# Residuals and output biases summed on TensorE in PSUM, and an inner layer two steps further behind, in a macaron block of MoE, gated recurrence and MoE

## The diff under test

In the outer layer's two read-outs TensorE first multiplies the residual y0 by a scaled identity (each_row) and the bias by a matrix with one row (row_0), both f32, into the PSUM tile, and then adds the f16 products with the states. VectorE's statistics and ScalarE's normalisation read that PSUM tile at full height in both halves; so that the second half's products cover all 128 rows, they run twice, over two overlapping stretches of the state buffer with zeros between them. At the join TensorE adds the state products, the tile acc_a, the tile y1 and the bias in the same way, and ScalarE copies the sum out. VectorE's steps y, biased, saved and x are gone; the tile y1 is a ScalarE copy now. acc_a has three buffers, y0 has two, and y0b, y1b and x1 are gone. LAG grows from 44 to 46, the tables have other numbers, and the plan's counts of passes and nanoseconds are changed.

```diff
-LAG = PART + 12
+LAG = PART + 14
 RING = 2 * STEPS
+OUTER_RING = RING + 2 * PART
...
-PASSES = dict(turned=1.2, project_v=2, project_u=2, project_b=0.6, read_out=1.6, logits=0.5)
-VECTOR_NS = dict(stats_x=210, moments_x=110, normed=250, y=220, stats_y=210, moments_y=110, x=220, stats=210,
+PASSES = dict(turned=1.2, project_v=2, project_u=2, project_b=0.6, read_out=1.6, residual=3, logits=0.5)
+VECTOR_NS = dict(stats_x=210, moments_x=110, normed=250, stats_y=210, moments_y=110, stats=210,
                  moments=110, low=210, top_logit=90, total=90, inv_total=90, top_probs=90, top_index=180,
-                 inv_pair=80, inverse=230, biased=200, saved=200)
+                 inv_pair=80, inverse=230)
 MULTIPLY_NS, GATHER_NS = 200, 275
-INNER_PASSES = dict(turned=1.8, project_v=1.8, project_u=1.8, project_b=0.6, read_out=1.8)
+INNER_PASSES = dict(turned=1.2, project_v=1.8, project_u=1.8, project_b=0.6, read_out=2.4, residual=2)
...
-AT_IN1 = dict(stats_x=3, moments_x=4, rstd_y=5, rstd_x=7, normed=8, turned=10, affine=13, project_v=16, y=16,
-              project_b=18, project_u=18, biased=20, gate_tanh=22, gate0=26, inverse0=28, gate1=36, saved=69,
-              inverse1=54, inverse2=72, inverse3=91)
+AT_IN1 = dict(stats_x=2, moments_x=3, rstd_y=4, rstd_x=6, normed=7, turned=9, affine=10, project_v=14,
+              project_b=15, project_u=15, y=15, gate_tanh=18, gate0=23, gate1=26, inverse0=28, inverse1=57,
+              inverse2=84, inverse3=91)
 AT_IN2 = (
-    dict(read_out=95, y=95, stats_y=96, moments_y=97, rstd_y=98, normed=105, turned=107, affine=109,
-            project_v=111, project_b=112, project_u=112, gate_tanh=114, gate0=115, inverse0=116, inverse1=135),
-    dict(read_out=159, y=159, biased=160, stats_y=161, moments_y=162, rstd_y=163, normed=169, turned=172,
-            affine=173, project_v=175, project_b=177, project_u=177, gate_tanh=178, gate0=179, inverse0=180,
-            inverse1=186))
-AT_JOIN = dict(read_out=119, x=121)
+    dict(residual=93, read_out=95, stats_y=97, moments_y=98, rstd_y=99, normed=104, turned=106, affine=110,
+            project_v=112, project_b=113, project_u=113, gate_tanh=114, gate0=116, inverse0=117, inverse1=147),
+    dict(read_out=159, residual=159, stats_y=161, moments_y=162, rstd_y=163, y=164, normed=169, turned=171,
+            affine=174, project_v=176, project_b=177, project_u=177, gate_tanh=179, gate0=181, inverse0=182,
+            inverse1=190))
+AT_JOIN = dict(read_out=123, residual=123, x=126)
 AT_FFN = dict(
-    a=dict(stats=37, moments=42, rstd=43, normed=53, turned=55, high=56, full=57, logits=61, logits_copied=67,
-           top_logit=84, exps=85, low=87, total=98, inv_total=101, probs=102, top_probs=105, pair=106,
-           top_index=112, inv_pair=117, mix=118),
-    b=dict(stats=122, moments=125, rstd=126, normed=134, turned=137, high=138, full=139, logits=144, low=145,
-           logits_copied=149, top_logit=152, exps=153, total=162, inv_total=166, probs=167, top_probs=169,
-           pair=170, top_index=173, inv_pair=175, mix=176))
+    a=dict(stats=38, moments=41, rstd=42, normed=48, turned=57, high=60, full=64, logits=70, logits_copied=81,
+           top_logit=83, exps=84, low=88, total=95, inv_total=107, probs=108, top_probs=111, pair=112,
+           top_index=114, inv_pair=118, mix=119),
+    b=dict(stats=127, moments=128, rstd=129, normed=135, turned=138, high=140, full=141, logits=145,
+           logits_copied=148, low=148, top_logit=151, exps=152, total=160, inv_total=162, probs=163,
+           top_probs=171, pair=172, top_index=172, inv_pair=177, mix=178))
 IN1 = dict(
-    dve=["stats_x", "moments_x", "normed", "biased", "inverse0", "inverse1", "saved", "inverse2", "inverse3"],
+    dve=["stats_x", "moments_x", "normed", *(f"inverse{n}" for n in range(PIECES))],
     pool=["var_y", "rstd_y", "eps_x", "rstd_x", "shift"],
     pe=["turned", "projected"],
     act=["affine", "y", "gate_tanh", "gate0", "gate1"])
 IN2 = [dict(
-    dve=["y", *(["biased"] if part == PARTS - 1 else []), "stats_y", "moments_y",
-         *(f"inverse{n}" for n in range(PIECES // PARTS))],
+    dve=["stats_y", "moments_y", *(f"inverse{n}" for n in range(PIECES // PARTS))],
     pool=["eps_y", "rstd_y", "shift"],
     pe=["read_out", "turned", "projected"],
-    act=["normed", "affine", "gate_tanh", "gate0"]) for part in range(PARTS)]
-JOIN = dict(dve=["x"], pool=[], pe=["read_out"], act=[])
+    act=[*(["y"] if part == PARTS - 1 else []), "normed", "affine", "gate_tanh", "gate0"]) for part in range(PARTS)]
+JOIN = dict(dve=[], pool=[], pe=["read_out"], act=["x"])
...
         def place(g, l):
-            return (l * RING + (g - l * LAG) % RING) * STATE
+            if l:
+                return (OUTER_RING + (g - LAG) % RING) * STATE
+            tile, t = divmod(g, STEPS)
+            half = (PARTS + 1) * (tile % 2) + (2 if t >= PART else 0)
+            return (half * PART + t % PART) * STATE
...
+                for tile in range(2):
+                    gap = place(tile * STEPS, 0) + PART * STATE
+                    pool.memset(hist[:, gap:gap + PART * STATE], 0.0).then_inc(consts_pool, 1)
...
+                pool.memset(row_0[:], 0.0).then_inc(consts_pool, 1)
+                pool.tensor_scalar(each_row[:], ident[:], Z_SCALE, None, ALU.mult).then_inc(consts_pool, 1)
+                pool.wait_ge(consts_pool, TOKEN_CONSTS - 1)
+                pool.memset(row_0[0:1, :], Z_SCALE).then_inc(consts_pool, 1)
...
                 if l == 0 and k == at["y"]:
                     act.wait_ge(stg.sem["pool"], stg.past(win, "pool", "shift", d))
-                    act.activation(y0[:], acc_a[q][:], ACT.Identity, scale=rs["x"][:, 0:1], bias=shift[:, 0:1])\
+                    act.wait_ge(in2[-1].sem["pe"], in2[-1].past(win, "pe", "read_out", d - 2))
+                    act.activation(y0[q][:], acc_a[win.tile(d) % 3][:], ACT.Identity, scale=rs["x"][:, 0:1], bias=shift[:, 0:1])\
+                       .then_inc(stg.sem["act"], 1)
+                if l == 1 and part == PARTS - 1 and k == at["y"]:
+                    act.wait_ge(stg.sem["dve"], stg.past(win, "dve", "stats_y", d))
+                    act.wait_ge(join.sem["pe"], join.past(win, "pe", "read_out", d - 1))
+                    act.activation(y1[:], bank[:, 2 * TOK:3 * TOK], ACT.Copy, scale=1.0 / Z_SCALE)\
                        .then_inc(stg.sem["act"], 1)
                 if l == 1 and k == at["normed"]:
                     act.wait_ge(stg.sem["pool"], stg.past(win, "pool", "shift", d))
-                    act.activation(xn[1][tokens, :], y1[tokens, :], ACT.Identity, scale=rs["y1"][tokens, 0:1],
-                                   bias=sh["y1"][tokens, 0:1]).then_inc(stg.sem["act"], 1)
+                    act.activation(xn[1][:], bank[:, 2 * TOK:3 * TOK], ACT.Identity, scale=rs["y1"][:, 0:1], bias=sh["y1"][:, 0:1])\
+                       .then_inc(stg.sem["act"], 1)
...
+            def join_x(win, k, d):
+
+                if k == AT_JOIN["x"]:
+                    col, i = column("b", win.tile(d) - 2)
+                    act.wait_ge(join.sem["pe"], join.past(win, "pe", "read_out", d))
+                    if win.tile(d) >= 2:
+                        act.wait_ge(acc_done[col], FFNS * i + 1)
+                    act.activation(x2[win.parity(d)][:], zb[1][1][:, 2 * TOK:3 * TOK], ACT.Copy,
+                                   scale=1.0 / Z_SCALE).then_inc(join.sem["act"], 1)
...
-                if k == at["biased"]:
-                    if win.static == 0:
-                        dve.wait_ge(small_loaded, 16 * SMALL_LOADS)
-                    dve.wait_ge(in1.sem["act"], in1.past(win, "act", "y", d))
-                    dve.tensor_tensor(y0b[win.parity(d)][:], y0[:], bo[:, 0, :], ALU.add).then_inc(in1.sem["dve"], 1)
-                if k == at["saved"]:
-                    dve.wait_ge(in2[-1].sem["dve"], in2[-1].past(win, "dve", "biased", d - 2))
-                    dve.tensor_tensor(x1[win.parity(d)][:], acc_a[win.parity(d)][:], bo[:, 1, :], ALU.add)\
-                       .then_inc(in1.sem["dve"], 1)
                 gate(win, in1, at, 0, k, d)
             def in_2(win, part, k, d):
-                stg, at, r = in2[part], AT_IN2[part], rows_of(part)
-                if k == at["y"]:
+                stg, at = in2[part], AT_IN2[part]
+                if k == at["stats_y"]:
                     dve.wait_ge(stg.sem["pe"], stg.past(win, "pe", "read_out", d))
-                    dve.wait_ge(in1.sem["dve"], in1.past(win, "dve", "biased", d))
-                    dve.scalar_tensor_tensor(out=y1[r, :], in0=zb[1][part][r, 2 * TOK:3 * TOK],
-                                             scalar=1.0 / Z_SCALE, in1=y0b[win.parity(d)][r, :],
-                                             op0=ALU.mult, op1=ALU.add).then_inc(stg.sem["dve"], 1)
-                if part == PARTS - 1 and k == at["biased"]:
-                    for p in range(PARTS):
```

(102 more changed lines are left out.)

28 lines of the change are left out of this document (13 added, 15 removed).

## The program it belongs to

```python
def _layer(x, g, b, W_in, b_in, W_h, b_h, W_out, b_out):      # recurrent, two of them
    x_n = layernorm(x) * g + b
    uv = einsum('btd,ed->bte', x_n, W_in) + b_in
    u, v = halves of uv, time first
    def step(h, uv_t):
        u_t, v_t = uv_t
        gate = sigmoid(u_t)
        cand = tanh(v_t + h @ W_h.T + b_h)
        h_new = gate * cand + (1.0 - gate) * h
        return h_new, h_new @ W_out.T + b_out
    ys = scan(step, 0, (u, v))
    return x + ys

def _ffn(x, gw, uw, dw):                       # 8 routed experts (top 2) and a shared one, 352 wide
    return silu(x @ gw.T) * (x @ uw.T) @ dw.T

x = x + 0.5 * moe(layernorm(x))
x = x + recurrent_1(recurrent_0(layernorm(x)))
x = x + 0.5 * moe(layernorm(x))
```

## Where the time went without the edit

| | before |
|---|---|
| time, median of 3 runs | 931.47 us |
| time of the profiled execution | 931.0 us |
| its span | 929.2 us |
| TensorE busy | 884.6 us (95%) |
| TensorE weight loads busy | 736.7 us (79%) |
| VectorE busy | 785.3 us (85%) |
| ScalarE busy | 537.5 us (58%) |
| GpSimd busy | 242.5 us (26%) |
| mean granted clock of TensorE, share of full | 0.976 |
| expert products gate and up, three forms (L1204) | 422.2, 275.9 us |
| down products (L1228) | 353.3 us |
| scan (L1071) | 321.1 us, 2,048 times |

### One profiled run, no edit

The page is one execution under the profiler, slowest core; times in us unless marked ns, Lnnn a source line. Parts: engine busy times, 40 slices in busy tenths (PEclk is TensorE's granted clock), DMA queues, the critical chain, the costliest instruction groups (busy, mean ns, idle before and its releaser), DMA issues.

```text
span 929.2 us, 35091 instructions
## 1 busy us (share of the span) xinstructions
PE 884.6 (95%) x11640; PEld 736.7 (79%) x11640; DVE 785.3 (85%) x4962; ACT 537.5 (58%) x2919; POOL 242.5 (26%) x630
## 2 busy tenths in 40 slices
PE   5789999999999999999999999999999999799998
PEld 4667888888888787888888887878888888688787
DVE  4677888899998999899999999999989998788655
ACT  5334656566666666575656666665756565555433
POOL 4222124132322232231423232322323131210201
PEclk9889999999999999999999999999999999689899
DMA  8100000000000000000000000000000000000000
GB/s 229 32 4 2 6 2 4 4 3 2 9 2 8 3 7 3 2 9 2 9 2 9 2 9 3 8 2 5 6 3 8 3 6 2 5 2 3 7 2 7
DMA packets 12580, 10.13 MB, mean 11 GB/s; under 512 B 2064, under 2 KB 11632, under 8 KB 12400
## 3 DMA queue, kind: packets, MB, share of 16 engines
q1 hardware_dynamic: 12400, 7.89, 3.1%
HBM read 6.84 MB, written 1.05 MB: 8 GB/s over the span
## 4 chain that ended last, share of the span: by engine, by line
PE 83%; DVE 8%; issue 4%; ACT 2%; POOL 1%; DMA 0%; DVEq 0%; SPq 0%; ACTq 0%
PE gu L1204 33%; PE dn L1228 23%; PE zb L1250 22%; DVE hist L1071 5%; ACT feed L835 2%; PE zb L1130 1%; PE zb L1151 1%; DVE feed L1102 1%; PE zb L1133 1%; PE zb L1124 1%; DVE hidden L1022 1%; PE zb L1166 0%; DVE y L944 0%; PE zb L1161 0%; POOL rt_exps_a L682 0%
## 5 line engine op out<-in xcount | busy, mean ns | idle before, releaser
L835 ACT ACTIVATE feed<-zb 128x4 f32<-128x4 f32 x2048 | 286.3, 177 | 317.8 <-PE zb L1250 294.3
L1204 PE MATMUL gu<-xs,w_hi 128*128 128x256 f16 (+3 forms) x2052 | 422.2, 272 | 5.8 <-DVE w_lo L1013 4.0
L1071 DVE TENSOR_TENSOR_SCAN hist<-coef,feed 128x24 f16<-128x24 f32 x2048 | 321.1, 195 | 70.5 <-ACT feed L835 36.7
L1250 PEld LDWEIGHTS zb<-hist,wh_hi 128*128 128x128 f16 x4096 | 257.0, 96 | 145.0 <-DVE hist L1071 91.1
L1250 PE MATMUL zb<-hist,wh_hi 128*128 128x2 f16 x4096 | 342.8, 170 | 22.8 <-DVE hist L1071 18.8
L1228 PE MATMUL dn<-wd,hidden 128*128 128x128 f32 x1890 | 353.3, 288 | 0.2
L1204 PE MATMUL gu<-xs,w_lo 128*128 128x256 f16 (+3 forms) x1026 | 275.9, 271 | 0.0
L1250 PE MATMUL zb<-hist,wh_lo 128*128 128x2 f16 x2048 | 273.7, 164 | 0.0
L1228 PEld LDWEIGHTS dn<-wd,hidden 128*128 128x128 f32 x1890 | 269.9, 192 | 3.3 <-DVE hidden L1022 0.6
L1022 DVE SCALAR_TENSOR_TENSOR hidden<-gu,silu 128x128 f32<-128x128 f32 (+1 forms) x864 | 238.1, 276 | 20.6 <-ACT silu L841 15.0
L1102 DVE TENSOR_TENSOR feed<-hist 128x16 f32<-128x16 f16 (+1 forms) x1067 | 187.7, 176 | 30.4 <-DVE hist L1071 4.1
(11 more groups left out here) (130 smaller groups left out, 663.5 us busy)
## 6 DMA issues: line engine op xcount, KB each, us to landing
w<-expert_gate SPq DMA_DIRECT2D x3, 352.0 KB, 6.2
w<-expert_up SPq DMA_DIRECT2D x3, 352.0 KB, 7.1
x<-x SPq DMA_DIRECT2D x32, 32.0 KB, 2.1
wd<-expert_down SPq DMA_DIRECT2D x4, 256.0 KB, 6.4
out<-acc_b SPq DMA_DIRECT2D x32, 32.0 KB, 1.8
wd<-expert_down SPq DMA_DIRECT2D x2, 192.0 KB, 7.4
w<-expert_gate SPq DMA_DIRECT2D x2, 176.0 KB, 6.8
w<-expert_up SPq DMA_DIRECT2D x2, 176.0 KB, 6.4
```

The lines of the kernel that those rows point to most:

```text
L835: act.activation(c_slots, z.unsqueeze(2).to_broadcast([P, SEQS, 2]), ACT.Tanh, scale=1.0 / Z_SCALE).then_inc(c_ready[l], 1)
L1071: dve.tensor_tensor_scan(out=hist[:, place(g, l):place(g, l) + STATE], data0=at_step(coef[l][d % 2], t), data1=feed[g % 2][:, l].rearrange ...
L1204: mm = pe.matmul(dst, part[g][:, r], src[:, low, c], start=(g == 0 and p == 0), stop=(p == last), skip_group_check=True)
L1250: mm = pe.matmul(z, wh16[w][:, l, :], hist[:, place(g - 1, l) + slot:place(g - 1, l) + STATE:SLOTS], start=False, stop=(n == 2), skip_grou ...
```

## Measured

New time over old: 1.0034, so close to no change.

The changed kernel takes 934.12 us (median of 8 runs, 932.66 to 935.42) beside 930.75 us for the kernel before (median of 8, 929.61 to 931.99): a ratio of 1.0034, with a 95% interval of 1.0025 to 1.0044. It is slower by 3 us.

What follows compares the result with a forecast made beforehand. The kernel was seen as a chain of 1,068 recurrent steps (slots), long where TensorE or VectorE gets too much. 931.5 - 10 + 16 + 1.6 = 939, less 3 for better placement: 936 us, 8 times in 10 between 917 and 953.

Steps and rivals of the forecast that it cites:

- the cost on TensorE: Seven f32 products and three more f16 ones per tile hold TensorE 1.7 us; 60% charged, 1.0 us a tile, 16 us.
- the gain from VectorE: Six operations per tile removed (two y, two biased, saved, x), 1.7 us; a third credited, 0.6 us a tile, 10 us.
- the lag: Two more steps of lag add two slots (recurrent steps) at the end of the kernel, 1.6 us.
- the stretch: 635 us of the kernel's middle, 0.80 us a slot; neither TensorE nor VectorE full everywhere, overloaded slots are long.
- the clock as granted in full: TensorE's clock was taken as already granted in full, so nothing comes back there.
- the y that was looked at: One VectorE y in an ordinary slot of the middle, used to price the six removed operations near 0.28 us each.
- ScalarE has room: ScalarE takes over two of VectorE's six removed operations and was said to have room for them.
- the 3 us of better placement: A lighter VectorE lets multiplies and gathers be placed better across the kernel, taken as 3 us back.

## Afterwards

### Why the prediction was right, and where it was not

The forecast was 936 us, slower, and the kernel took 934.12 us beside 930.75 us. The direction and the size were right. Of the terms, the cost on TensorE was near, the gain from VectorE was put higher than the operations alone brought, a gain of the read-out was missed, and the lag had the wrong sign.

**The main cause.** The f32 products on TensorE cost more than the savings measured beside them. With these products alone left out the kernel took 919.67 us, which is 12.6 us below the changed one by the ratios to the kernel before (0.9898 and 1.0034). Against them stand VectorE's six operations (put back, they cost 6.3 us) and the full-height weights of the first read-out (at half height again, 3.4 us). That leaves 2.9 us. The longer lag, with the join moved along, brought 3.0 us. The kernel is still 3 us slower, so some 3 us more of cost come with the new arithmetic, and no run separated them. Each of these figures is good to about 2 us only.

**Where it shows.** In the middle tiles the two sides balance: the 64 slots of a tile take 50.74 us after the change and 50.83 us before, and up to outer step 895 the changed kernel is 1.5 us faster. It loses 4.2 us behind that step. There the granted clock of TensorE is at the lower of its two levels for some 31 us in either kernel, successive f32 products stand 0.43 us apart in place of 0.22 us, and three slots that hold them took 2.01, 1.84 and 1.76 us; without the products they took 0.75, 0.83 and 0.75 us. Of the 4.2 us, 1.3 us come with the lag: the inner layer by itself at the end has two more slots, and with the lag and the join moved alone that stretch grew by so much.

**How much is the arithmetic.** That depends on the tables. With the lag of 46 steps and each arithmetic with its own tables, the old one takes 0.9968 of the time before and the new one 1.0034: 6.1 us. With the new tables in both it is nothing (1.0032 and 1.0034), with the old tables in both 14 us (0.9968 and 1.0118). Of the 6.1 us only 0.4 us lie in outer steps 0 to 895 (712.4 and 712.8 us); 2.5 us lie in the last two tiles, 1.0 in the inner layer alone, 1.6 after the last step and 1.3 before the first, where kernels that are alike there differ by 1 us (6.8 us in all between the two traces). What beside the f32 products makes up that share, the second set of state products and the shifted plan among it, was not separated.

**What bounds the stretch.** It was said that neither TensorE nor VectorE is full everywhere and that slots with too much of either are long. Right: 23 to 29 of the 64 slots of a tile stand at 0.74 or 0.75 us in every kernel, and edits of one slot's work moved that slot and left most others within 0.03 us.

**The products on TensorE.** The forecast charged 1.0 us a tile (16 us) for f32 and f16 products together, 60% of the time that they were taken to hold TensorE, with the slots of the second half and of the join overfilled because the plan counts an f32 product as one pass though a down product counts two. In the middle tiles the f32 products cost 0.69 us each tile, 12.6 us in all. Right in kind, and sharper than said: the join's three and the second half's two cost 0.40 and 0.30 us, because in those slots TensorE has nothing else left that could be moved away, and the first half's two cost 0.02 us. That the slots are overfilled was tried too: with the second half's products one slot earlier, its slot fell from 1.05 to 0.82 us and the slot before did not grow. (That kernel as a whole was 11.4 us slower, since at the join the same move only shifted the long slot by one and delayed statistics that the recurrence then waited for.) The forecast also took the clock as granted in full and priced every tile alike. That holds up to step 895, not for the last two tiles and what follows.

**The operations taken from VectorE.** A third of 1.7 us a tile was credited, 10 us, since the y that was looked at stood in an ordinary slot. Put back beside the new work they cost 6.3 us. But the y of the second half, with y1b and the statistics behind it, stood ahead of three scans, and those three slots shrank from 2.92 to 2.37 us. With the operations put back they grew to 2.50 us only, for the statistics did not have to follow y again. The other 0.42 us of each tile, 6.7 us over 16 tiles by estimate, may be a gain of that shorter chain or of the shifted plan; no run shows which, so whether 10 us was too much stays open.

**What was missed.** The forecast saw of the full-height read-outs only the second half's additional products, as a cost. In the first half the full height is a gain: a load of 128 state columns took 0.14 us and one of 64 columns 0.2 us, and the slot of that read-out went from 1.11 to 0.78 us; 64 columns put back alone brought it to 1.06 us and the kernel to 936.34 us.

**The lag.** Two more slots at the end were charged, 1.6 us. They are there: with the lag alone, the time of the inner layer by itself at the end grew from 33.3 to 34.6 us. But that kernel, in which the join also moves along by four half slots, took 927.13 us beside 930.09 us, 3.0 us less. About 1 us of that goes with the granted clock (0.978 beside 0.976 on average). The step that failed is that the lag costs only and gives nothing: with the inner layer's steps and the join at other places of the window the plan deals the expert products otherwise, and two long slots of each tile (0.84 and 0.87 us) fell to 0.74 and 0.76 us. Over the middle tile that is 0.12 us, since other slots grew, and 1.9 us over outer steps 0 to 895. Whether the later steps, the join's place or the new dealing brings this was not separated.

**The tables.** The forecast took 3 us back for multiplies and gathers that a lighter VectorE lets the plan place better; no run tried that by itself, and the new tables had no term. With the old arithmetic the new tables cost 6 us (from 927.13 to 933.26 us, each beside its own runs of the kernel before), 2.8 us of it in outer steps 0 to 895; the mean granted clock was lower as well, 0.975 for 0.978. With the new arithmetic the old tables cost 7.8 us. Each set fits its own arithmetic: in the new one with the old tables, an expert silu, the tanh and the gate of the inner layer stood between two recurrent tanhs, and that slot took 1.08 us in place of 0.74; the same three stood there, with the same 1.08 us, in the kernel with the lag back at 44. A table's worth is not a term that can be added. It was also said that ScalarE has room. On average it has (58% busy), in such a slot it has none.

So the agreement of the sum is in part chance. Against the forecast the f32 products cost 3.4 us less (12.6 for 16), the first read-out gave 3.4 us, and the lag with the join gave 3.0 us where 1.6 us was charged, all of which make the kernel faster than forecast; VectorE's operations alone brought 4 us less, the 3 us of better placement is not shown, and some 3 us of the new arithmetic's cost are in no term. Still open is whether the lag is worth the same under the new arithmetic: the run with 44 steps there took 938.68 us, but its largest loss, 0.34 us in one slot of each tile, came where a tanh and a gate had to share a slot.

### What to carry to other kernels

Where a short recurrent chain sets the pace, ask of a piece of work not how long it is but what else its slot can give up: three f32 products in a slot with nothing movable cost 0.40 us, two in an ordinary slot 0.02 us. Try the parts of a change apart, and those that look like a price as well: the lag with the join moved along made the kernel 3 us faster, and that was buried under the rest of the change. Do not judge by the middle alone: there the changed kernel was even with the one before, and it lost its 3 us at the end, where the clock was at the lower level and the added TensorE work cost about double. When the arithmetic changes, the schedule's tables have to be fitted again before it is judged, and the plan has to count every engine whose queue the chain passes: here slots in which ScalarE, which it does not count, had a silu, a tanh and a gate at once grew from 0.74 to 1.08 us.

### What the runs showed of the hardware

- Fewer weight columns load slower. An f16 load of 128 state columns took 143 ns, of 64 columns 198 ns; of 128 columns of the expert weights 97 ns, of 96 columns 123 ns. The Trainium skill ("TensorE: Matmul & The Clock Gate", Weight-path perf modes — Fast Weight Load (FWL) and DoubleRow) states that the fast load is on when the number of weights is 128 and the type is not FP32. By that rule both the 64 and the 96 columns fall out of it, and the trace agrees for f16. For f32 it agrees in part: loads of 128 columns for f32 products took about 190 ns, but those for f32 transposes (L1124) about 140 ns, no more than the f16 state columns.
- The first load of 64 columns also started later, 0.42 us after the load of the down product ahead of it in place of 0.22 us. It was so in all middle tiles, and in the kernel before as well. The trace names nothing that it waited for.
- At a granted clock of 0.50 (1.2 GHz) the loads of successive f32 products stood 0.43 us apart (796.28, 796.71, 797.14 us), where the products stood 0.22 us apart at 1.00. The slots with f32 products grew from 1.19 to 2.01 us and from 1.05 to 1.84 and 1.76 us; in the kernel without these products the same slots took 0.75, 0.83 and 0.75 us at that level.
- Slots repeat closely. In eleven tiles, slots that an edit did not touch had the same mean within 0.01 us in most cases (0.83 us in slot 18 with the f32 products, without them and with half-height weights), so effects of 0.02 us a tile can be read from the trace where the total time, with an interval of 0.1 to 0.2%, can't show them.
